# Local attention of an eight-core kernel: 128-token tiles of two blocks, scores by query rows and by key rows

**Trace summary.** One profiled execution on the slowest core, in us unless ns is written; L12 is line 12 of the kernel. 1 busy time (PEld: TensorE's weight loads), 2 busy tenths in 40 slices (PEclk: granted clock), 3 DMA queues, 4 the chain that ended last, 5 costly groups with the idle time before them and its releaser, 6 DMA issues.

```text
span 321.2 us, 6969 instructions; the slowest of 8 cores (315.9 to 321.2 us)
## 1 busy us (share of the span) xinstructions
PE 284.9 (89%) x2459; PEld 193.9 (60%) x2459; DVE 233.9 (73%) x594; ACT 189.3 (59%) x461; POOL 198.9 (62%) x210
## 2 busy tenths in 40 slices
PE   5499799999999999987689997999899899798885
PEld 5376675444445544673467666766676667676564
DVE  2424967698899894477799886988698798696531
ACT  2255206665576457305487778667867967865633
POOL 8200643979987689409879775676477596675310
PEclk9557967999999999999999999999999999999999
DMA  3893000000000000000000000000000000000000
GB/s 91 249 331 114 7 0 2 1 3 2 2 2 2 1 3 2 2 2 0 0 2 1 1 3 0 2 1 2 1 2 1 2 0 0 3 1 16 0 7 17
DMA packets 3304, 7.07 MB, mean 22 GB/s; under 512 B 443, under 2 KB 2387, under 8 KB 3015
## 3 DMA queue, kind: packets, MB, share of 16 engines
q1 hardware_dynamic: 3271, 6.63, 6.6%
HBM read 6.34 MB, written 0.30 MB: 21 GB/s over the span
## 4 chain that ended last, share of the span: by engine, by line
DVE 14%; PE 14%; ACT 10%; issue 9%; POOL 8%; ACTq 0%; DVEq 0%; POOLq 0%
ACT local_probs L1282 3%; POOL local_probs L1497 3%; POOL local_rot_sin L1474 2%; PE bank_f L1206 2%; DVE local_neg_max L1389 2%; DVE local_exp_bias L1394 2%; DVE local_rot L1347 2%; ACT L1314 2%; POOL local_rot L1480 2%; PE bank_sc L1146 2%; ACT local_gel L1314 1%; PE bank_a L1178 1%; DVE local_rot L1379 1%; PE bank_a L1119 1%; POOL v_mix L1492 1%
## 5 line engine op out<-in xcount | busy, mean ns | idle before, releaser
L1497 POOL TENSOR_TENSOR local_probs<-local_probs,local_rsum 116x360 f32<-116x360 f32 x40 | 37.4, 936 | 42.7 <-DVE local_rsum L1400 42.4
L771 DVE TENSOR_REDUCE max_part<-bank_m 116x1 f32<-116x512 f32 x80 | 52.7, 687 | 9.6 <-PE bank_m L602 9.3
L738 ACT ACTIVATE probs<-bank_s 128x464 f32<-128x464 f32 x80 | 41.6, 557 | 15.2 <-PE bank_s L631 10.2
L1282 ACT ACTIVATE local_probs<-bank_sc,local_exp_bias,local_rinv 116x180 f32<-116x180 f32 x80 | 39.3, 495 | 16.1 <-DVE local_exp_bias L1394 15.9
L926 POOL TENSOR_TENSOR sums<-sums,probs 128x580 f32<-128x580 f32 x28 | 39.6, 1414 | 4.1 <-ACT probs L738 0.5
L602 PE MATMUL bank_m<-k,q 128*116 128x512 f16 x80 | 33.4, 423 | 2.9 <-DVE max_part L771 2.4
L1474 POOL TENSOR_TENSOR local_rot_sin<-local_qk,rope_l 116x256 f32<-116x256 f32 x40 | 33.0, 847 | 0.2 <-ACT local_qk L1247 0.2
L926 POOL TENSOR_TENSOR sums<-probs 128x580 f32<-128x580 f32 x16 | 22.6, 1413 | 15.9 <-ACT probs L738 14.8
L630 PE MATMUL bank_s<-q,k 128*128 128x116 f16 (+1 forms) x128 | 32.1, 295 | 0.0
L631 PE MATMUL bank_s<-q,k 128*128 128x116 f16 (+1 forms) x128 | 32.1, 293 | 0.0
L1146 PE MATMUL bank_sc<-kT,qT 128*116 128x180 f32 x160 | 31.0, 315 | 0.0
(11 more groups left out here) (217 smaller groups left out, 671.4 us busy)
## 6 DMA issues: line engine op xcount, KB each, us to landing
ffn<-in_ffn SPq DMA_DIRECT2D x2, 1668.0 KB
mla_vo<-in_mla_vo SPq DMA_DIRECT2D x1, 644.0 KB, 5.7
rope<-in_rope SPq DMA_DIRECT2D x1, 580.0 KB
early<-in_early SPq DMA_DIRECT2D x1, 321.5 KB, 5.9
x<-in_x_own SPq DMA_DIRECT2D x1, 290.0 KB
mla_qk<-in_mla_qk SPq DMA_DIRECT2D x1, 260.0 KB, 9.2
wmod<-in_wmod SPq DMA_DIRECT2D x1, 256.0 KB, 5.1
out<-x SPq DMA_DIRECT2D x2, 116.0 KB
```

The source lines that it names most:

```text
L738: act.activation(out, of, ACT.Exp).then_inc(exp_done, 1)
L771: dve.tensor_reduce(max_part[0:T, u % 2, t, j:j + 1], bank_m[(u * MAXIMA + i) % NMB][0:T, :], AX.X, ALU.max, negate=True).then_inc(max_fre ...
L1282: ex = act.activation(probs[:, t.two, i, :], bank.data[0:T, h * KEYS:(h + 1) * KEYS], ACT.Exp, bias=exp_bias[:, t.two, i:i + 1], scale=rin ...
L1497: pool.tensor_tensor(probs[:, t.two, hs, :], probs[:, t.two, hs, :], rsum[:, t.two, hs, None].to_broadcast([T, 2, KEYS]), ALU.mult).then_i ...
```

**Old kernel.**

| what | value |
|---|---|
| median of 2 runs | 331.08 us (327.95 to 334.21) |
| the profiled execution | 323.4 us, its span 321.2 us |
| spans of the 8 cores | 315.9 to 321.2 us |
| TensorE matmul, whole span | 284.9 us busy (89%) |
| VectorE | 233.9 us (73%) |
| GpSimd | 198.9 us (62%) |
| ScalarE | 189.3 us (59%) |
| TensorE in 160 to 300 us | 127.7 of 140 us busy |
| VectorE in 160 to 300 us | 116.3 of 140 us busy |

**Task.**

```python
DIM, DEPTH, HEADS, DIM_HEAD, WINDOW = 128, 2, 8, 64, 64
def local_attention(q, k, v):
    ...
    bq = q.reshape(b, h, w, WINDOW, d) * QK_SCALE
    ...
    bk, bv = (look_around(bk), look_around(bv))
    ...
    sim = jnp.einsum('bhwid,bhwjd->bhwij', bq, bk)
    mask = (i < j) | (i > j + WINDOW) | (j == -1)
    sim = jnp.where(mask, -jnp.finfo(sim.dtype).max, sim)
    attn = jax.nn.softmax(sim, axis=-1)
    out = jnp.einsum('bhwij,bhwjd->bhwid', attn, bv)
def _layer(x, wqkv, qs, ksc, wo, lg, lb, w1, b1, w2, b2):
    h = shift_token(x)
    q, k, v = jnp.split(h @ wqkv, 3, axis=-1)
    ...
    q = l2norm(q) * qs
    k = l2norm(k) * ksc
    q, k = rotary_xpos(q, k)
    o = local_attention(q, k, v)
    x = x + o @ wo
    ...
    h = a * jax.nn.gelu(g, approximate=False)
    x = x + h @ w2 + b2
```

**Patch.** The 580 tokens are now four tiles of 128 and one of 68. A tile holds two blocks of 64 queries. Scores are made twice. `maxima` makes them with queries on partitions, for the row maximum alone. `score` makes them again with keys on partitions; `shift` adds the negated maxima to them by a product with a bf16 diagonal that GpSimd fills, and the exponentials of the result are weights that already lie as the value product needs them. So the transposes of the weights and their copies are gone. Both kinds of scores contract over 64 partitions, with the even heads in partitions 0 to 63 and the odd heads in 64 to 127, into separate banks. The sum of the weights comes out of a column of ones beside the values, and the output is divided instead of the weights. q and k are scaled on GpSimd before they are turned over, the sine products move from GpSimd to VectorE and read PSUM, the copies of q and k out of PSUM are gone, and the previous block's values come by DMA within SBUF instead of a GpSimd copy. All eight PSUM banks form one pool, assigned use by use from a table, and the order of the stages is a new table.

```diff
 TR, NR = 111, 4
-NX = NT + NR
+TL, NTL = 128, 5
+WIDTHS = (TL,) * (NTL - 1) + (NQ - TL * (NTL - 1),)
...
-KEYS = WIN + T
-FIRST = T - WIN
+KEYS = 2 * WIN
+BLOCKS = TL // WIN
+VW = LD + 1
...
+LOCAL_AT = dict(
...
+    q=(1.60, 4.47, 7.22, 9.88, 11.88, 44.45, 49.04, 63.06, 64.04, 77.84),
...
+    maxima=(12.80, 18.26, 28.56, 33.50, 47.61, 61.79, 67.99, 83.81, 86.14, 96.40),
...
+    score=(13.96, 19.42, 31.36, 34.66, 51.25, 66.82, 69.15, 84.97, 87.30, 99.43),
...
-        bank_a = [Bank(ctx, nc, f"bank_a{i}", [P, BANK]) for i in range(2)]
-        bank_t = Bank(ctx, nc, "bank_t", [P, BANK])
-        bank_s = [Bank(ctx, nc, f"bank_sc{i}", [P, BANK]) for i in range(2)]
-        bank_p = Bank(ctx, nc, "bank_p", [P, BANK])
-        bank_o = Bank(ctx, nc, "bank_ol", [P, BANK])
-        bank_f = Bank(ctx, nc, "bank_f", [P, BANK])
-
...
+LOCAL_BANK = dict(
+    q=((1,), (5,), (3,), (4,), (5,), (4,), (3,), (5,), (3,), (1,)),
...
+            def maxima(t):
+                for name in ("qT", "kT"):
+                    use[name, t.n].wait_read(pe)
+                for r in range(2):
+                    use["maxima", t.n, r].wait_free(pe)
+                first = [t.t == 0 and c == 0 for c in range(BLOCKS)]
+                half = [slice(r * WIN, (r + 1) * WIN) for r in range(2)]
+                out = lambda r, b: use["maxima", t.n, r].data[b.start:b.stop, :].rearrange("p (h k) -> p h k", h=PAIRS)
+                for c, b in enumerate(t.blocks):
+                    n, v = b.stop - b.start, 0 if first[c] else 1
+                    for r in range(2):
+                        pe.matmul(out(r, b), eye[half[r], 0:n], g.mask[half[r], v:v + 1, :].to_broadcast([WIN, PAIRS, KEYS]), start=True, stop=False)
+                for p in range(PAIRS):
+                    for c, b in enumerate(t.blocks):
+                        keys = slice(t.own.start + b.start, t.own.start + b.start + KEYS)
+                        for r in range(2):
+                            mm = pe.matmul(out(r, b)[:, p, :], qT[half[r], t.two, p, b], kT[half[r], t.l, p, keys], start=False, stop=(p == PAIRS - 1))
+                            if p == PAIRS - 1 and c == BLOCKS - 1:
+                                mm.then_inc(use["maxima", t.n, r].full, 1)
+            def score(t):
+                for r in range(2):
+                    use["score", t.n, r].wait_free(pe)
+                half = [slice(r * WIN, (r + 1) * WIN) for r in range(2)]
+                grid = lambda r: use["score", t.n, r].data[:, :].rearrange("k (p q) -> k p q", p=PAIRS)
+                for keys in range(BLOCKS):
+                    v = 7 if keys == 1 and t.t == 0 else 5 + keys
+                    for r in range(2):
+                        pe.matmul(grid(r)[half[keys]], eye[half[r], :], g.mask[half[r], v:v + 1, :].to_broadcast([WIN, PAIRS, P]), start=True, stop=False)
+                own = WIN + t.own.start
+                for p in range(PAIRS):
+                    pieces = [(half[0], slice(0, t.w), own), (half[1], t.blocks[0], own - WIN), (half[1], t.blocks[1], own + WIN)]
+                    for rows, b, key in pieces:
+                        for r in range(2):
+                            mm = pe.matmul(grid(r)[rows, p, b], kT[half[r], t.l, p, key:key + WIN], qT[half[r], t.two, p, b], start=False, stop=False)
+                mm.then_inc(score_mm, 1)
+            def shift(t, r):
+                pe.wait_ge(diag_done, 2 * t.n + r + 1)
+                grid = use["score", t.n, r].data[:, :].rearrange("k (p q) -> k p q", p=PAIRS)
+                for c, b in enumerate(t.blocks):
+                    n = b.stop - b.start
+                    mm = pe.matmul(grid[:, :, b], g.mask[0:t.w, 2 + c, :], diag[0:t.w, t.two, r, :, 0:n], start=False, stop=(c == BLOCKS - 1))
+                mm.then_inc(use["score", t.n, r].full, 1)
+            def weigh(t, i):
+                bank = use["weigh", t.n, i]
+                if i == 0:
+                    for r in range(2):
+                        use["score", t.n, r].wait_read(pe)
+                    use["v", t.n].wait_read(pe)
+                    pe.wait_ge(v_moved, 16 * (t.n + 1))
+                    wait(pe, v_passed, 16 * t.moved)
+                bank.wait_free(pe)
+                for n in range(LH // 2):
+                    h = i * LH // 2 + n
+                    for c, b in enumerate(t.blocks):
+                        value = (v_cross, v_own)[c]
+                        mm = pe.matmul(bank.data[b.start:b.stop, n * VW:(n + 1) * VW], probs[:, t.two, h % 2, h // 2, b], value[:, t.slot, h, :],
+                                       start=True, stop=True)
+                mm.then_inc(bank.full, 1)
...
+            def turn_out(t):
+                use["weigh", t.n, 1].wait_read(pe)
+                bank = use["oT", t.n]
+                bank.wait_free(pe)
                 for c in range(PAIRS):
-                    mm = pe.transpose(bank_t.data[:, c * T:(c + 1) * T], flat(rot[:, t.two, i])[:, c * P:(c + 1) * P], ident[0:T, 0:T])
+                    mm = pe.transpose(bank.data[:, c * TL:c * TL + t.w], flat(o_rows[0:t.w, t.two])[:, c * P:(c + 1) * P], ident[0:t.w, 0:t.w])
...
+            def square(t, name, i):
...
+                act.activation(flat(sq[0:t.w, t.two, i]), bank.data[0:t.w, :], ACT.Square).then_inc(bank.free, 1)
...
+            def exp(t, r):
+                act.activation(probs[:, t.two, r, :, 0:t.w], use["score", t.n, r].data[:, :].rearrange("k (p q) -> k p q", p=PAIRS)[:, :, 0:t.w],
+                               ACT.Exp).then_inc(use["score", t.n, r].free, 1)
...
+            def rotate(t, name, i):
+                bank, rope = use[name, t.n], g.rope_l[0:t.w, t.l, t.t:t.t + 1]
+                bank.wait_read(dve, but=1)
                 if t.n >= 2:
-                    bank_t.wait_full(dve, (("qT", "kT")[i], t.n - 2))
-                dve.tensor_tensor(rot[:, t.two, i], qk[:, t.two, i], g.rope_l[:, t.l, t.t:t.t + 1, i, :].to_broadcast([T, LH, LD]),
-                                  ALU.mult).then_inc(cos_done, 1)
+                    use[("qT", "kT")[i], t.n - 2].wait_full(dve)
+                wait(dve, added[i], t.n - 1)
+                heads = bank.data[0:t.w, :].rearrange("p (h d) -> p h d", d=LD)
+                dve.tensor_tensor(rot[0:t.w, t.two, i], heads, rope[:, :, i, :].to_broadcast([t.w, LH, LD]), ALU.mult).then_inc(turned[i], 1)
+                for j in range(2):
+                    to, of = slice(j * half, (j + 1) * half), slice((1 - j) * half, (2 - j) * half)
+                    sin = dve.tensor_tensor(rot_sin[0:t.w, t.two, i, :, to], heads[:, :, of], rope[:, :, 2 + i, to].to_broadcast([t.w, LH, half]), ALU.mult)
+                sin.then_inc(bank.free, 1)
...
+            def maximum(t, r):
+                use["maxima", t.n, r].wait_full(dve)
+                wait(dve, diag_done, 2 * (t.n - 2) + r + 1)
+                dve.tensor_reduce(neg_max[0:t.w, t.two, r, :], use["maxima", t.n, r].data[0:t.w, :].rearrange("p (h k) -> p h k", h=PAIRS),
+                                  AX.X, ALU.max, negate=True).then_inc(use["maxima", t.n, r].free, 1)
+            def divide(t, i):
+                bank, heads = use["weigh", t.n, i], slice(i * LH // 2, (i + 1) * LH // 2)
+                o = bank.data[0:t.w, 0:LH // 2 * VW].rearrange("p (h d) -> p h d", d=VW)
+                bank.wait_full(dve)
+                dve.reciprocal(rsum[0:t.w, t.two, heads], o[:, :, LD]).then_inc(rsum_done, 1)
+                dve.wait_ge(rsum_done, 2 * t.n + i + 1)
...
+                dve.tensor_tensor(o_rows[0:t.w, t.two, heads, :], o[:, :, 0:LD], rsum[0:t.w, t.two, heads, None].to_broadcast([t.w, LH // 2, LD]),
+                                  ALU.mult).then_inc(bank.free, 1)
...
+            def scale(t, i):
+                pool.wait_ge(newton_step, t.n * 3 + 3)
+                pool.wait_ge(added[i], t.n + 1)
+                heads = rot[0:t.w, t.two, i]
+                pool.tensor_tensor(heads, heads, rinv[0:t.w, t.two, i * LH:(i + 1) * LH, None].to_broadcast([t.w, LH, LD]), ALU.mult).then_inc(scaled[i], 1)
+            def diagonal(t, r):
+                use["maxima", t.n, r].wait_read(pool)
+                if t.n >= 2:
+                    use["score", t.n - 2, r].wait_full(pool)
+                pool.tensor_tensor(diag[0:t.w, t.two, r], eye[0:t.w, None, :].to_broadcast([t.w, PAIRS, WIN]),
+                                   neg_max[0:t.w, t.two, r, :, None].to_broadcast([t.w, PAIRS, WIN]), ALU.mult).then_inc(diag_done, 1)
...
+            def move(t):
+                use["v", t.n].wait_read(sp)
+                wait(sp, v_moved, 16 * t.n)
+                if t.n >= NV:
+                    use["weigh", t.n - NV, 1].wait_full(sp)
+                sp.dma_start(v_cross[0:WIN, t.slot], v_own[0:WIN, t.slot]).then_inc(v_moved, 16)
+            def pass_on(t):
+                if t.t + 1 < NTL:
+                    wait(sp, v_passed, 16 * t.moved)
+                    if t.n + 1 >= NV:
```

(59 more changed lines are left out.)

672 lines of the change are left out of this document (317 added, 355 removed).

**Outcome.** Change in run time: -13.1%.

The changed kernel takes 283.31 us (median of 11 runs, 281.98 to 284.02) against 327.7 us of the kernel before (median of 10 runs, 323.24 to 334.57): a ratio of 0.8688, 95% interval 0.8645 to 0.8731, or some 42 us. The medians of before hold some runs in which one die is slower; the ratio leaves them out.

What follows compares the result with a forecast made beforehand. TensorE was taken to bound the local layers: 48 us off it, 18 us added for doubled scores and masks, some 30 us lighter, plus a few us of waits. Likeliest 36 us go: 295 us, range 272 to 322 us.

Steps and rivals of the forecast that it cites:

- The 36 us: Whole kernel: the time forecast as likeliest to go, from TensorE's lighter work and fewer waits, leaving 295 us.
- the forecast of a slower kernel: Products on separate row halves don't overlap, TensorE gets 20 us more work, about 343 us; slower had chance 0.11.
- TensorE bounds them: Local layers from 142 us on, about 179 us: TensorE is the bound, 18.5 of 20 us busy.
- The terms of the sum: TensorE, local layers: 48 us off, 18 us added for scores and masks, some 30 us lighter.
- 38.1 us for the transposes: TensorE, local layers: the weight transposes go, counted as 19.7 + 18.4 us.
- 10.3 us for half the value projection: TensorE: two half-tile value products take a full product's time each, so half goes, about 10.3 us.
- 18 us for the doubled scores: TensorE: if pairs overlap, scores and masks cost about 6.2 us a tile, 18 us in all above before.
- 30 us less work for TensorE: Local layers: TensorE ends some 30 us lighter if pairs of products overlap.
- Neighbouring products on separate row halves overlap: Score products: pairs on separate row halves and banks run side by side, scores and masks about 6.2 us a tile.
- The rival, that they don't overlap: Score products run one after another, TensorE gets 20 us more work, about 343 us; slower had chance 0.11.
- The others get lighter, a few us of waits go: GpSimd loses the 37.4 us weight division, VectorE small steps; four rounds a tile become two, saving a few us of TensorE's waits.

**Why the prediction was right in its time, and where its steps failed.**

The prediction was 295 us, with 272 to 322, and faster by over 2% at 0.82. Measured were 283.3 us against 327.7, 0.8688 of before (0.8645 to 0.8731). Time and direction hold. Three of its steps don't, and their errors partly cancelled. The 36 us were also taken off 331 us, the median of two runs, while the forecast of a slower kernel (20 us more, 343 us) started from the profiled 323.4 us; from there the same 36 us give 287 us.

**The main cause of the outcome.** TensorE's work nearly bounds the new stage and did not bound the old one, and the scores that the new stage makes twice cost little because products in different quarters of the array run side by side. The local layers fell from 178.5 to 138.7 us. In the new stage TensorE is busy for 103.5 of 105 us. The overlap is shown: the same kernel with its score products only reordered, so that neighbours share a part of the array, took 311.5 us against 281.0 (the change's ratio times the 323.5 us that the kernel before took on that chip), so 29 to 30 of the 41 to 42 us gained hang on it. It is shown too that the stage before did not hang on the work of TensorE, VectorE or GpSimd that the runs took away: without 108 of the 160 weight transposes (12 us), or 25 of the 37 us of GpSimd's division, or most of VectorE's copies (15 us), or all three at once, the kernel before took 0.998 to 1.005 of its time. Not shown is which part of the restructuring freed that stage. What is left is ScalarE, whose work the change cut from 121.6 to 75.1 us, the number of rounds in a tile, in which ScalarE and VectorE waited for each other, the order of the stages, and the dealing of the PSUM banks. That it is the rounds is argued from those waits and from what the runs exclude; none of the four was tried alone.

**"TensorE bounds them": wrong for the kernel before.** The prediction took 18.5 of 20 us busy as the bound. That share was no sign of one: with three of four weight transposes left out in nine of the ten tile passes, 12 us by their starts, the time did not move (1.0001, 0.9955 to 1.0047). The record of a short product is long beside the distance to the next: in the changed kernel the value products last 0.22 us each and two of them start every 0.06 us. So a busy TensorE can still take more products. The page "Perfetto Trace Analysis" of the Trainium skill says this in "Identifying the Most-Contended Engine": matmul busy share isn't a good measure for how close TensorE is to its limit. The trace and this run agree.

**The terms of the sum: mis-sized, nearly all of them.** The prediction took 38.1 us for the transposes and 10.3 us for half the value projection off TensorE. Groups whose records interleave each count the time in which they overlap. From start to start the four transposes of a head pair took 0.45 us, 18 us in all, and the two half products of the values 0.96 us together, where the one full product now takes 0.86: 1 us saved in ten tiles. On the other side it added 18 us for the doubled scores, at half their serial price. They take 2.36 us in a full tile and 4.6 us in a narrow one, 28 us in all, where the single ones took 30 to 34: they gave 2 to 6 us back. The product that adds the negated maxima had no term at all; it takes 0.53 us in a full tile, some 5 us in all by estimate. The forecast was 30 us less work for TensorE, the profile shows 23 (154.8 to 131.3 us busy). That the sum came so close is luck, and so is the forecast time that rests on it, since less work for TensorE was worth nothing in the kernel before.

**"Neighbouring products on separate row halves overlap": right, and stronger than forecast.** Not two but four products ran side by side, since the order goes round row halves and column halves: four mask products of 512 columns take 0.24 us, where one alone would take about 0.21 by an estimate from the mask of before (360 columns in 0.15 us). The rival, that they don't overlap, was given 343 us, with 20 us more work for TensorE than before. With overlap mostly undone it had 7 us more (161.6 against 154.8 us busy) and the kernel took 311.5 us, so even then it would have been faster than before. "TensorEngine Tiling (Array Packing)" of the Trainium skill lists 64 by 64 as a mode of four tiles that operate independently ("Tiling Modes"); the trace agrees, with 32 records in 0.87 us.

**"The others get lighter, a few us of waits go": far too small in effect.** As 12 us less of TensorE's work, and less work for VectorE and GpSimd, moved nothing in the kernel before, its time was made by something else: the waits between engines, the order, or ScalarE. What the change did there counts for more than the few us of the forecast; how much each of them is worth was not measured. GpSimd's relief alone was worth nothing in the kernel before, and with 31.8 us of work put back on it the changed kernel lost 12 to 13 us: what a relief is worth depends on the structure around it.

**TensorE in the new stage.** With 12 of 16 maxima products left out, 8 us less of TensorE's busy time, the time fell by 5 to 6 us. So TensorE nearly bounds the changed kernel, with GpSimd's scalings close behind.

**What to carry to other kernels.**

Before a sum is made from TensorE's groups, read their cost from start to start in the timeline, since the busy times of interleaved groups count overlaps twice (38.1 us of transposes by their groups were 18 by their starts) and busy 91% can mean unbound. Before an engine is called the bound, take work off it and see if the end moves; here three reliefs did nothing one by one and together. The restructured kernel has fewer rounds, fewer and larger instructions and a new order; which of these made the difference was not separated. Products that need only 64 rows and 64 columns should go round the four quarters of the array in turn, into separate banks: that order alone was worth 29 to 30 us here.

**What the runs showed of the hardware that was not expected.**

A second block of only 4 queries breaks the overlap. In the last tile of a layer (68 tokens) the stationary operands alternate between 64 and 4 columns. Its 32 maxima records take 2.7 us instead of 0.87, though they do less work, and its 32 value products 3.7 us instead of 1.1. Its scores by key rows, whose stationary operand is 64 columns wide throughout, lose nothing: 0.98 us (199.92 to 200.90) against 1.03 in a full tile. The changed kernel's timeline: weight loads within the last tile of the first layer, then the maxima of the last tile of the second, 2.79 us where a full tile's group shows 1.04 us from its first start to its last end:

```profile
194.43 0.19 PEld L1224 LDWEIGHTS bank<-kT,local_qT 64*64 64x64 f32 x4 [0.23 <-issue]
...
194.80 0.09 PEld L1224 LDWEIGHTS bank<-kT,local_qT 64*4 64x4 f32 x4 [0.17 <-issue]
...
195.11 0.19 PEld L1224 LDWEIGHTS bank<-kT,local_qT 64*64 64x64 f32 x4 [0.22 <-issue]
...
251.74 2.79 PE L1224 MATMUL bank<-kT,local_qT 64*64 64x128 f32 x32
```

The maxima of the first layer's last tile in the kernel with its score products reordered, where the width changes three times in them and not seven:

```profile
207.16 4.03 PE L1224 MATMUL bank<-kT,local_qT 64*64 64x128 f32 x32
```

At each change of width in the changed kernel's maxima the weight load waits some 0.2 us (0.17 to 0.23). With the loss in the value products, that comes to 1.9 + 2.6 us in each of the two last tiles, 9 us of TensorE's time in the kernel. The waits are not the whole of it: in the reordered kernel, with four waits of this length, the group took 3.96 us from its first start to the next group's, where a full tile's took 2.44 there (180.27 to 182.71). What makes up the rest stays open. In the kernel before, halves of 64 and 52 columns did overlap: both value products together took 0.96 us. "TensorEngine Tiling (Array Packing)" of the Trainium skill states under "Key Properties" that a change of tiling mode drains TensorE; the gaps agree with that. A last tile padded to two full blocks was not tried.

The exponentials of before were each followed by a record of 194 ns that reads the accumulated sum, 15.6 us by the group. By their starts it costs less: it begins 0.10 us before its exponential ends, and the next exponential begins 0.09 us later (231.34, 231.74 and 231.83 us with the three reliefs together), so that both kinds of records cover 42.9 us where the exponentials alone have 39.3. The column of ones beside the values has made the reading unneeded.
